# The projection to q, k and v: full-precision products replaced by three products of rounded parts, and the stage's engines rearranged

### What is the reference?

```python
def _layernorm(x, axis=-1, eps=1e-05):
    m = jnp.mean(x, axis=axis, keepdims=True)
    v = jnp.var(x, axis=axis, keepdims=True)
    return (x - m) / jnp.sqrt(v + eps)

def _L1_attn_ref(h, Wqvk, Wo):
    B, S, D, H = (2, 512, 256, 16)
    HD = D // H
    b, s, d = h.shape
    qvk = (h @ Wqvk).reshape(b, s, 3, H, HD)
    q, v, k = (qvk[:, :, 0], qvk[:, :, 1], qvk[:, :, 2])
    scores = jnp.einsum('bshi,bthi->bsth', q, k)
    ...
    weights = jax.nn.softmax(scores, axis=2)
    wv = jnp.einsum('bsth,bthi->bshi', weights, v).reshape(b, s, d)
    return wv @ Wo

x = x + 0.5 * _L0_ffn_ref(_layernorm(x, axis=-1), ...)
x = x + _L0_attn_ref(_layernorm(x, axis=-1), ...)
x = x + 0.5 * _L0_ffn_ref(_layernorm(x, axis=-1), ...)
x = x + 0.5 * _L1_ffn_ref(_layernorm(x, axis=-1), L1_ffn_W_fc, L1_ffn_W_proj)
x = x + _L1_attn_ref(_layernorm(x, axis=-1), L1_attn_Wqvk, L1_attn_Wo)
x = x + 0.5 * _L1_ffn_ref(_layernorm(x, axis=-1), L1_ffn_W_fc, L1_ffn_W_proj)
```

### Which lines change?

The normalised, turned tile is kept in two rounded parts (`xT1`, copied out of PSUM by ScalarE, and `xT2`, the rest, by VectorE), and so are the weights (`w1`, `w2`). Each full-precision product becomes three products of rounded parts: first by first, first by rest and rest by first. The statistics are taken per four tiles, two portions ahead of the first product and the others one portion per group, and the power -0.5 is taken on GpSimd instead of a square root on ScalarE and a reciprocal on VectorE. VectorE normalises four tiles ahead. ScalarE copies v out instead of VectorE. The loops over groups are unrolled.

```diff
-        ln = stats_buffers(s, T)
-        w = s.sb("w", [P, DC, 3 * D])
-        xn, xT = s.sb("xn", [P, 2, D]), s.sb("xT", [P, 2, DC, N])
+        raw, tmp, var = s.sb("ln_raw", [P, T, 6]), s.sb("ln_tmp", [P, 4, T]), s.sb("ln_var", [P, T])
+        ln = dict(mean=s.sb("ln_mean", [P, T]), rstd=s.sb("ln_rstd", [P, T]))
+        half_neg = s.sb("half_neg", [P, TT])
+        w_raw = s.sb("w_raw", [P, DC, 3 * D])
+        w1, w2 = s.sb("w1", [P, DC, 3 * D], F32R), s.sb("w2", [P, DC, 3 * D], F32R)
+        xn = s.sb("xn", [P, TT, D])
+        xT1, xT2 = s.sb("xT1", [P, 2, DC, N], F32R), s.sb("xT2", [P, 2, DC, N], F32R)
         parts = [s.sb(f"parts{j}", [P, 2, N], F32R) for j in range(4)]
...
         block = ctx.enter_context(nc.Block())
         columns = (0, P, 2 * D, 2 * D + P)
 
...
+        @block.gpsimd
+        def _(pool):
+            pool.memset(half_neg[:, :], -0.5).then_inc(half_set, 1)
+            pool.wait_ge(half_set, 1)
+            for q in range(G):
+                at = slice(q * TT, (q + 1) * TT)
+                pool.wait_ge(var_done, q + 1)
+                pool.tensor_tensor(ln["rstd"][:, at], var[:, at], half_neg[:, :], ALU.pow).then_inc(rstd_done, 1)
+
         @block.tensor
         def _(pe):
-            pe.wait_ge(w_in, 16)
-
-            def transposes(t, k):
+            def transposes(t):
                 pe.wait_ge(m["xn_ready"], t + 1)
-                wait_if(pe, m["xT_done"], t - 1)
+                if t > 1:
+                    pe.wait_ge(m["xT2_done"], t - 1)
                 for c in range(DC):
-                    mm = pe.transpose(trp[k][:, c, :], xn[:, k, c * P:(c + 1) * P], core["ident"][:, :])
+                    mm = pe.transpose(trp[t % 2][:, c, :], xn[:, t % TT, c * P:(c + 1) * P], core["ident"][:, :])
                 mm.then_inc(m["tr_done"], 1)
 
             for t in range(TT):
-                transposes(t, t % 2)
-
-            def step(g, k, position):
-                pe.wait_ge(m["xT_done"], g * TT + TT)
+                transposes(t)
+            pe.wait_ge(w2_done, 1)
+            for g in range(G):
+                pe.wait_ge(m["xT2_done"], g * TT + TT)
                 for j in range(4):
                     n = g * 4 + j
-                    wait_if(pe, m["part2"], n - 3)
-                    for c in range(DC):
-                        mm = pe.matmul(qp[j][:, :], w[:, c, columns[j]:columns[j] + P], xT[:, k, c, :],
-                                       start=(c == 0), stop=(c == DC - 1))
+                    if n > 3:
+                        pe.wait_ge(m["part2"], n - 3)
+                    k = 0
+                    for w, z in ((w1, xT1), (w1, xT2), (w2, xT1)):
+                        for c in range(DC):
+                            mm = pe.matmul(qp[j][:, :], w[:, c, columns[j]:columns[j] + P], z[:, g % 2, c, :],
+                                           start=(k == 0), stop=(k == 5))
+                            k += 1
                     mm.then_inc(m["q_ready"], 1)
-                    if position != "last":
-                        transposes(g * TT + (TT + j), j % 2)
+                    if g + 1 < G:
+                        transposes(g * TT + (TT + j))
                 for j in range(TT):
                     t = g * TT + j
-                    wait_if(pe, m["v_done"], t - 1)
-                    for c in range(DC):
-                        mm = pe.matmul(vp[j % 2][:, :, :].rearrange("p h e -> p (h e)"), xT[:, k, c, j * P:(j + 1) * P],
-                                       w[:, c, D:2 * D], start=(c == 0), stop=(c == DC - 1))
+                    if t > 1:
+                        pe.wait_ge(m["v_done"], t - 1)
+                    k = 0
+                    for z, w in ((xT1, w1), (xT1, w2), (xT2, w1)):
+                        for c in range(DC):
+                            mm = pe.matmul(vp[j % 2][:, :, :].rearrange("p h e -> p (h e)"), z[:, g % 2, c, j * P:(j + 1) * P],
+                                           w[:, c, D:2 * D], start=(k == 0), stop=(k == 5))
+                            k += 1
                     mm.then_inc(m["v_ready"], 1)
-
-            groups(pe, step)
 
         @block.scalar
         def _(act):
-            act_std(act, ln, core["cols"][:, 0:1])
-
-            def xT_out(t, k, gk, j):
+            def turned_out(t):
                 act.wait_ge(m["tr_done"], t + 1)
-                act.activation(xT[:, gk, :, j * P:(j + 1) * P], trp[k][:, :, :], ACT.Copy).then_inc(m["xT_done"], 1)
-
+                if t >= 2 * TT:
+                    act.wait_ge(m["v_ready"], t // TT * TT - TT)
+                at = slice(t % TT * P, (t % TT + 1) * P)
+                act.activation(xT1[:, t // TT % 2, :, at], trp[t % 2][:, :, :], ACT.Copy).then_inc(m["xT1_done"], 1)
+
+            act.wait_ge(w_in, 16)
+            act.activation(w1[:, :, :], w_raw[:, :, :], ACT.Copy).then_inc(w1_done, 1)
             for t in range(TT):
-                xT_out(t, t % 2, 0, t)
-
-            def step(g, k, position):
-                if position != "last":
-
-                    wait_if(act, m["v_ready"], g * TT)
+                turned_out(t)
+            for g in range(G):
                 for j in range(4):
                     n = g * 4 + j
                     act.wait_ge(m["q_ready"], n + 1)
-                    wait_if(act, stored[j], g * 16)
+                    if g:
+                        act.wait_ge(stored[j], g * 16)
                     act.activation(parts[j][:, 0, :], qp[j][:, :], ACT.Copy).then_inc(m["part1"], 1)
-                    if position != "last":
-                        xT_out(g * TT + (TT + j), j % 2, 1 - k, j)
-
-            groups(act, step)
+                    if g + 1 < G:
+                        turned_out(g * TT + (TT + j))
+                for j in range(TT):
+                    t = g * TT + j
+                    act.wait_ge(m["v_ready"], t + 1)
+                    act.activation(v[:, t, :, :], vp[j % 2][:, :, :], ACT.Copy).then_inc(m["v_done"], 1)
 
         @block.vector
         def _(dve):
-            dve_stats(dve, x, T, ln)
-
-            def normalise(t, k):
-                wait_if(dve, m["tr_done"], t - 1)
-                dve_normalise(dve, xn[:, k, :], x, ln, t).then_inc(m["xn_ready"], 1)
-
+            def part(q):
+                at = slice(q * TT, (q + 1) * TT)
+                for t in range(q * TT, (q + 1) * TT):
+                    dve.bn_stats(raw[:, t, :], x[:, t, :]).then_inc(raw_done, 1)
+                mean_sum, mean_diff, dev_sum, diff_sq = (tmp[:, n, at] for n in range(4))
+                dve.wait_ge(raw_done, (q + 1) * TT)
+                dve.tensor_tensor(mean_sum, raw[:, at, 1], raw[:, at, 4], ALU.add).then_inc(ln_step, 1)
+                dve.tensor_tensor(mean_diff, raw[:, at, 1], raw[:, at, 4], ALU.subtract).then_inc(ln_step, 1)
+                dve.tensor_tensor(dev_sum, raw[:, at, 2], raw[:, at, 5], ALU.add).then_inc(ln_step, 1)
+                dve.wait_ge(ln_step, 6 * q + 3)
+                dve.tensor_scalar(ln["mean"][:, at], mean_sum, 0.5, None, ALU.mult).then_inc(ln_step, 1)
+                dve.scalar_tensor_tensor(out=diff_sq, in0=mean_diff, scalar=0.25, in1=mean_diff,
+                                         op0=ALU.mult, op1=ALU.mult).then_inc(ln_step, 1)
+                dve.tensor_scalar(dev_sum, dev_sum, 1.0 / D, EPS, ALU.mult, ALU.add).then_inc(ln_step, 1)
+                dve.wait_ge(ln_step, 6 * q + 6)
+                dve.tensor_tensor(var[:, at], dev_sum, diff_sq, ALU.add).then_inc(var_done, 1)
+
+            def normalise(t):
+                dve.wait_ge(rstd_done, t // TT + 1)
+                if t >= TT:
+                    dve.wait_ge(m["tr_done"], t - TT + 1)
+                dve_normalise(dve, xn[:, t % TT, :], x, ln, t).then_inc(m["xn_ready"], 1)
+
+            def turned_rest(t):
+                dve.wait_ge(m["xT1_done"], t + 1)
+                at = slice(t % TT * P, (t % TT + 1) * P)
+                dve.tensor_tensor(xT2[:, t // TT % 2, :, at], trp[t % 2][:, :, :], xT1[:, t // TT % 2, :, at].bitcast(F32),
+                                  ALU.subtract).then_inc(m["xT2_done"], 1)
+
+            part(0)
+            part(1)
             for t in range(TT):
-                normalise(t, t % 2)
-
-            def step(g, k, position):
-                if position != "last":
-                    normalise(g * TT + TT, 0)
+                normalise(t)
+            dve.wait_ge(w1_done, 1)
+            dve.tensor_tensor(w2[:, :, :], w_raw[:, :, :], w1[:, :, :].bitcast(F32), ALU.subtract).then_inc(w2_done, 1)
+            for t in range(TT):
+                turned_rest(t)
+            for t in range(TT, 2 * TT):
+                normalise(t)
+            part(2)
+            for g in range(G):
                 for j in range(4):
                     n = g * 4 + j
                     dve.wait_ge(m["part1"], n + 1)
                     dve.tensor_tensor(parts[j][:, 1, :], qp[j][:, :], parts[j][:, 0, :].bitcast(F32),
```

(26 more changed lines are left out.)

### Where does the old version spend its time?

How to read it: one execution, slowest core, us unless ns; L and a number is a source line. 1 busy time by engine, 2 the same in 40 slices (tenths; PEclk the granted TensorE clock), 3 DMA queues, 4 the chain that set the end, 5 groups by cost and what they waited for, 6 DMA issues and landing times. The chain is left out here.

```text
span 3660.4 us, 71106 instructions
## 1 busy us (share of the span) xinstructions
PE 3283.5 (90%) x25849; PEld 2127.3 (58%) x25849; DVE 2414.0 (66%) x3587; ACT 2007.2 (55%) x3958; POOL 1094.9 (30%) x1130
## 2 busy tenths in 40 slices
PE   4999979996899967867399999999999999999897
PEld 3899869995788956744133333333333333333786
DVE  6334335545434348883488888888688888884599
ACT  2455522222345534532077787777577777778555
POOL 1666533321656666521010101010011101010254
PEclk8999979997999978989599999999799999999999
DMA  5355410000245521013110100000010101000000
GB/s 203 121 169 177 144 51 23 23 9 13 86 167 174 173 90 35 15 43 154 34 28 9 27 12 24 15 19 20 11 28 7 32 6 29 6 2 2 27 18 29
DMA packets 122514, 206.23 MB, mean 56 GB/s; under 512 B 18896, under 2 KB 75984, under 8 KB 122192
## 3 DMA queue, kind: packets, MB, share of 16 engines
q1 hardware_dynamic: 109904, 168.43, 14.0%
q0 software_dynamic: 12288, 33.57, 2.8%
HBM read 127.48 MB, written 73.92 MB: 55 GB/s over the span
## 5 line engine op out<-in xcount | busy, mean ns | idle before, releaser
L1958 DVE TENSOR_REDUCE soft4h_top<-soft4h_ap 128x2 f32<-128x1024 f32 (+3 forms) x1152 | 1257.9, 1132 | 276.5 <-PE soft4h_ap L1779 187.3
L1916 ACT ACTIVATE soft4h_p<-soft4h_st 128x512 f32<-128x512 f32 (+3 forms) x2304 | 1175.7, 560 | 366.9 <-PE soft4h_st L1841 313.2
L1841 PE MATMUL soft4h_st<-soft4h_qs,soft4h_ks 50*128 50x512 f32 (+3 forms) x2304 | 791.0, 445 | 5.9 <-issue 5.9
L1779 PE MATMUL soft4h_ap<-soft4h_ks,soft4h_qs 48*128 48x512 f32 (+3 forms) x2304 | 715.5, 447 | 71.9 <-DMA soft4h_ks<-soft_qk_parts 42.3
L1865 PE MATMUL soft4h_op<-soft4h_p,soft4h_vh 128*17 128x256 f32 (+1 forms) x8704 | 717.2, 383 | 8.3 <-ACT soft4h_op_sb L1926 8.1
L1841 PEld LDWEIGHTS soft4h_st<-soft4h_qs,soft4h_ks 50*128 50x128 f32 x2304 | 339.2, 187 | 497.1 <-ACT soft4h_p L1916 397.3
L547 DVE TENSOR_TENSOR experts_h<-experts_h 128x512 fp32r<-128x512 f32 x248 | 211.9, 868 | 402.4 <-ACT experts_h L521 402.4
L1779 PEld LDWEIGHTS soft4h_ap<-soft4h_ks,soft4h_qs 48*128 48x128 f32 x2304 | 315.0, 191 | 143.9 <-DVE soft4h_top L1958 89.3
L468 PE MATMUL experts_yp<-moe_first,experts_h 128*128 128x256 f32 x1984 | 367.7, 283 | 0.0
L1865 PEld LDWEIGHTS soft4h_op<-soft4h_p,soft4h_vh 128*17 128x17 f32 x8704 | 151.7, 95 | 317.0 <-ACT soft4h_p L1916 154.0
L468 PEld LDWEIGHTS experts_yp<-moe_first,experts_h 128*128 128x128 f32 x1984 | 310.1, 189 | 0.7
(11 more groups left out here) (241 smaller groups left out, 4998.1 us busy)
## 6 DMA issues: line engine op xcount, KB each, us to landing
moe_raw<-in_up SPq DMA_DIRECT2D x48, 512.0 KB, 3.2
moe_raw<-in_dn SPq DMA_DIRECT2D x48, 512.0 KB, 3.3
experts_xr<-slots_x SPq DMA_DIRECT2D x46, 512.0 KB, 4.5
slots_y<-moe_xn SPq DMA_DIRECT2D x46, 512.0 KB
soft_qk_parts<-soft4p_parts SPq DMA_DIRECT2D x32, 512.0 KB, 2.7
soft4h_qs<-soft_qk_parts SPq DMA_DIRECT2D x384, 32.0 KB
slots_x<-route_blank SPq DMA_DIRECT2D x23, 512.0 KB, 14.7
soft4h_ks<-soft_qk_parts SPq DMA_DIRECT2D x128, 64.0 KB
```

The lines of the kernel that those rows point to most:

```text
L1779: return pe.matmul(ap[slot][:, h, 0:width], qs[k][b:b + KA, t * P:(t + 1) * P], ks[k][b:b + KA, c * N:c * N + width], start=True, stop=c ! ...
L1841: pe.matmul(bank[h][:, lo:N], ks[k][b:b + KS, kt * P:(kt + 1) * P], qs[k][b:b + KS, g * N + lo:(g + 1) * N], start=True, stop=True).then_i ...
L1916: act.activation(p[i % P_RING][:, h, lo:N], st[(2 * i + h) % ST_RING][:, lo:N], ACT.Exp, scale=SCALE).then_inc(m["exp_done"], 1)
L1958: dve.reduce_max(top[g % 2][:, :, t % TG, c:c + 1], ap[slot][:, :, 0:width], AX_X).then_inc(m["a_free"], 1)
```

### How fast was the old version?

| | us |
|---|---|
| median of 3 runs | 3673.42 |
| lowest and highest run | 3646.33, 3682.37 |
| the profiled execution's own time | 3662.27 |
| its span in the trace | 3660.4 |
| weights of the projection issued to the last copy of v | 1609.6 to 1719.6 |

### Faster or slower?

Change in run time: -0.75%.

| | before | after |
|---|---|---|
| median of 12 runs each, us | 3663.74 | 3633.01 |
| lowest to highest | 3646.33 to 3689.35 | 3627.14 to 3664.2 |
| ratio to before, 95% interval | | 0.9925 [0.9903, 0.9947] |
| span of the profiled execution | 3660.4 | 3625.8 |
| the projection: issue of its weights to the first load of the next stage | 111.43 | 89.83 |

The kernel became faster by about 27 us (0.0075 x 3663.74; interval 19 to 36). Both traces cut at the edges of the projection say where. Each row is a stretch: its length, then busy time and count of TensorE, its weight loads, VectorE, ScalarE and GpSimd, the granted TensorE clock, the DMA share and GB/s. This is the kernel before; its second row is the projection, and the last holds the six groups of the projection from the second to the seventh.

A forecast was written before the change was run, and what follows sets the result against it. The prediction took TensorE to set the projection's pace. About 2 us a group, 16 over eight groups, plus 6 at the start gave -22 us and 3650 us, between 3628 and 3668.

The forecast's parts named there:

- The products: Projection groups: six rounded products at 1.4 and 0.72 us replace full ones at 1.72 and 0.88, saving 1.9 us a group.
- The waits: Projection groups: with tiles normalised a group ahead, waits for them fall by a few tenths of a us a group.
- The start: Before the first q product: 8 statistics instead of 32 save 7.9 us, splitting gives back about 2, so 6 us earlier.
- forecast at 7.9 us a group: Projection, VectorE's work in one group: 7.9 us, under TensorE's 9.4, so VectorE is not the new limit.
- The way to a slower kernel that the forecast named: Projection: copy, subtraction and transpose wait for each other through two transposition buffers; a group takes 13.5 us, the kernel 3684.
- The sum: Whole kernel: -22 us, 16 over the projection's eight groups and 6 at its start, all on the path.

### Why was the prediction right?

**The cause.** The kernel became faster because TensorE, which sets the pace of the projection, needs less time for the products, and because VectorE was arranged so that it does not take that back; a shorter start came with it. The projection fell from 111.43 to 89.83 us in the trace, 21.60 us: 5.83 in its start and 15.77 in its eight groups. A middle group gave 2.11 us (11.44 to 9.33), the first 1.76 and the last 1.37. With the full-precision products put back into the changed kernel, a middle group rose to 11.20 us, almost the 11.44 of before, and the projection to 101.55. Neither half of the change gives the whole: the rounded products alone, in the old order of work, took 6.40 us off the projection, the new order alone 9.88, and both together 21.60, which is 5.32 more than their sum.

**The products.** The forecast priced a full-precision product at two records of 0.43 us and a rounded one at 0.23 (512 columns), the latter from records of the stage before, and expected 1.9 us a group from the products. Putting the products back into the changed kernel cost 1.87. In the new trace 24 rounded products of 512 columns took 5.63 us, which is 0.23 each, and 24 of 256 columns 3.13. The Trainium skill ("FP8 and Floating Point Precision", section "TensorE Precision Notes") says that a true fp32 product takes 4 passes through the array; an estimate from that, with one pass for a rounded product, is that three of them cost three quarters of a full one. The trace is near it: in the last group, whose blocks follow each other without transposes, a block of six rounded products takes 5.47 / 4 = 1.37 us and one of two full products took 6.86 / 4 = 1.72, a ratio of 0.80.

**The waits.** A few tenths of a group were to come from normalising four tiles ahead. With the full-precision products put back, the new order alone gave 0.24 us a group (11.44 to 11.20): about 0.17 by the tile that TensorE waited for between the second and the third block, and 0.06 in the products of v. With the rounded products the same order is worth 1.12 us a group (10.45 to 9.33), of which one group of the old order shows 0.77 between its blocks, behind tiles normalised late, and 0.34 in the products of v, behind VectorE's copies. The forecast had no such term; it priced both parts of the change made at once, where this does not show.

**The start.** The forecast took 7.9 us off for 24 statistics fewer before the first product and added 2 for the split weights and tiles. Measured from the issue of the weights to the first product of q: 16.40 us before, 8.19 with the new order and the full-precision products, and 10.57 with the rounded ones, so 8.2 off and 2.4 back.

**VectorE.** It was forecast at 7.9 us a group, under TensorE's 9.4, and so not the limit. It was busy 40.56 / 6 = 6.8 us on average over the six middle groups, and 7.5 in a group that holds a whole portion of statistics, and TensorE had no gap. The verdict held, but a sum below TensorE's does not show it. With v's copies put back on VectorE it was busy 8.27 us a group on average (8.80 with a whole portion of statistics), still under 9.33, and a group took 10.28: the third product of v waited 0.76 us for a copy that stood behind other work. With the rounded products in the old order of work a group took 10.45, so that they gave 0.99 us instead of 1.87. The forecast took v's copies as replaced on VectorE by subtractions of like size; that they left it is worth 0.95 us a group, 5.7 us over the six middle ones. The way to a slower kernel that the forecast named, a chain through the two transposition buffers, did not appear: the blocks of q and k start 1.52 to 1.63 us apart.

**The whole time.** The sum was -22 us and the projection gave -21.60, 5.83 of it in the start against a forecast of 6 and 15.77 in the groups against 16. The ratio gives -27 us with an interval of 19 to 36, which holds that. The medians moved by 31, and the measured 3633.01 lies 17 us under the forecast 3650, near the lower end of its range. Ten of these 17 us were there before the change: the median of 12 runs of the kernel before was 3663.74, while the forecast started from 3673.42, the median of three. The rest is roughly what the medians moved beyond 22.

Two profiled executions differ by 13.0 us outside the projection, 12.0 in the stage of the heads, where the granted clock stayed at half for longer after a pause in the one before (1664.0 us against 1652.0). That stage took 1652.0 us with the full-precision products put back, 1656.2 with the rounded products in the old order and 1657.2 with v's copies back on VectorE. In the kernel after and the three variants the ratio gives 3 to 7 us more than the projection's trace, each time inside the interval. What lies beyond the projection goes with the granted clock of each run, the mean over its execution: of the 12 runs of the kernel after, the fastest took 3627.14 us at 0.945 and the slowest 3664.20 at 0.931. Runs at the same clock, 0.943 to 0.945, compare as follows. The kernel before took 3653.0 us in the mean (six of the 25 runs taken beside the experiments). The kernel after took 22.4 us less (seven runs), with the full-precision products put back 10.1 less (two runs), with the rounded products in the old order 7.6 less (three) and with v's copies back on VectorE 14.0 less (four). The projection's traces give 21.60, 9.88, 6.40 and 15.41. So the change's own share is about the projection's, and the rest of the 27 or 31 us went with the clock that the runs got. Whether the change has a part in that clock stays open; no run here separates it.

### What carries over to other kernels?

Where a trace shows an engine busy almost without a gap, price the change in that engine's own steps, taken from like instructions elsewhere in the trace: here that gave 1.9 us a group for 1.87. Then check the others not by their busy sum but in the order of their queue: for each buffer that the faster engine will want back, ask what its reader still has to finish first. Here the faster products needed their readers rearranged in the same change; alone they gave only about half (0.99 of 1.87 us a group).

### What was not expected of the hardware?

In both kernels the first group starts at half clock. After 16 us or 11 us in which TensorE was busy for only 2.2, its first two blocks run at a granted clock of 0.60 before and 0.51 after (0.50 is 1.2 GHz), and the first block of six rounded products takes 2.90 us against 1.63 later. The stretch up to the first product and the first two blocks, before and then after:

```profile
1609.58:1625.98 16.40, 2.18 (x9) 1.30 (x9) 13.81 (x44) 3.14 (x6) 0.00 (x0) 0.50 0.14 48
1625.98:1632.14 6.16, 6.16 (x11) 2.71 (x11) 1.01 (x2) 0.87 (x2) 0.00 (x0) 0.60 0.00 0
...
1606.97:1617.54 10.57, 2.21 (x8) 1.39 (x9) 9.01 (x32) 2.88 (x5) 2.37 (x3) 0.50 0.23 76
1617.54:1623.40 5.86, 5.86 (x16) 4.49 (x17) 4.59 (x18) 0.87 (x2) 1.01 (x1) 0.51 0.11 43
```

The first group is 2.35 us longer than a middle one before (13.79 against 11.44) and 2.70 after (12.03 against 9.33). The forecast left this out, and the two nearly cancel; that is luck, as nothing in its sum saw to it.
